# A state-space layer and a ternary feed-forward layer: loop written out, B projected in four column groups, B's broadcast loads issued by ScalarE

**Trace summary.** How to read it: one execution, slowest core, us unless ns; L and a number is a source line. 1 busy time by engine, 2 the same in 40 slices (tenths; PEclk the granted TensorE clock), 3 DMA queues, 4 the chain that set the end, 5 groups by cost and what they waited for, 6 DMA issues and landing times.

```text
span 2643.6 us, 48924 instructions
## 1 busy us (share of the span) xinstructions
PE 2482.4 (94%) x13442; PEld 2093.5 (79%) x13442; DVE 2207.8 (84%) x3743; ACT 2185.7 (83%) x4108; POOL 1993.7 (75%) x2184
## 2 busy tenths in 40 slices
PE   5678999999999999999999999999999999999987
PEld 4557888888888888888888888888888888887776
DVE  7999888897979879798897979889797988989631
ACT  4768889898988979888898988989898997989643
POOL 4777778777877877888787788878787887788632
PEclk7779999999999999999999999999999999999999
DMA  6542332333333333334233333334334333333332
GB/s 236 168 152 78 135 116 97 120 127 103 117 134 109 112 106 121 118 116 133 89 132 102 125 122 114 116 100 136 98 120 134 117 102 116 120 110 108 104 120 97
DMA packets 105502, 315.81 MB, mean 119 GB/s; under 512 B 11520, under 2 KB 28800, under 8 KB 104704
## 3 DMA queue, kind: packets, MB, share of 16 engines
q1 hardware_dynamic: 105152, 311.84, 35.0%
HBM read 294.49 MB, written 20.45 MB: 119 GB/s over the span
## 4 chain that ended last, share of the span: by engine, by line
PE 44%; DVE 22%; issue 15%; ACT 13%; POOL 5%; DVEq 1%; ACTq 0%; DMA 0%; POOLq 0%; SPq 0%
PE bank L1061 27%; DVE h L1331 12%; PE ysum L1097 7%; ACT decay L874 4%; POOL drive L638 3%; PE bank L1048 3%; PE bank L1025 2%; PE bank L1000 2%; DVE raw_a L1278 2%; PE bank L974 2%; ACT L704 2%; DVE bank L1211 2%; PE bank L1077 1%; DVE bank L1240 1%; DVE u L1211 1%
## 5 line engine op out<-in xcount | busy, mean ns | idle before, releaser
L1331 DVE TENSOR_TENSOR_SCAN h<-decay,state,drive 128x256 f32<-128x256 f32 x2048 | 1379.2, 732 | 196.7 <-ACT decay L874 138.0
L638 POOL TENSOR_TENSOR drive<-b_all,du 128x512 f32<-128x512 f32 x1024 | 1305.7, 1286 | 271.1 <-DVE h L1331 269.9
L874 ACT ACTIVATE decay<-delta,a_neg 128x256 f32<-128x256 f32 x2048 | 876.3, 467 | 162.2 <-DVE h L1331 158.2
L1097 PE MATMUL ysum<-ident,h 128*128 128x128 f32 x4096 | 536.7, 278 | 63.6 <-DVE h L1331 56.4
L1097 PEld LDWEIGHTS ysum<-ident,h 128*128 128x128 f32 x4096 | 479.1, 143 | 127.0 <-DVE h L1331 70.3
L1061 PE MATMUL bank<-b_hi,ring 128*128 128x512 f32 x1024 | 414.0, 404 | 22.7 <-DVE raw_a L1285 11.8
L1061 PE MATMUL bank<-a_hi,ring 128*128 128x512 f32 x1024 | 407.3, 398 | 10.7 <-DVE u L1211 9.8
L598 POOL TENSOR_TENSOR a_lo<-raw_a,a_hi 128x1024 fp32r<-128x1024 f32 x127 | 302.6, 2384 | 151.1 <-ACT a_hi L846 130.4
L1061 PE MATMUL bank<-b_lo,ring 128*128 128x512 f32 x1024 | 402.6, 393 | 0.0
L1061 PE MATMUL bank<-a_lo,ring 128*128 128x512 f32 x1024 | 400.1, 391 | 0.0
L1048 PE MATMUL bank<-fx,ring 128*128 128x512 f32 x1024 | 285.5, 414 | 16.0 <-DVEq L1268 6.2
(11 more groups left out here) (104 smaller groups left out, 3336.1 us busy)
## 6 DMA issues: line engine op xcount, KB each, us to landing
ring<-w_scratch SPq DMA_DIRECT2D x320, 512.0 KB, 3.3
b_all<-b_scratch SPq DMA_DIRECT2D x128, 512.0 KB, 4.3
ring<-w_scratch SPq DMA_DIRECT2D x64, 256.0 KB, 2.7
stage<-in_w_ffn SPq DMA_DIRECT2D x20, 512.0 KB, 5.8
w_scratch<-in_w_ffn SPq DMA_DIRECT2D x20, 512.0 KB, 4.2
xT<-in_x_t SPq DMA_DIRECT2D x32, 256.0 KB, 2.8
x_tok<-in_x SPq DMA_DIRECT2D x32, 256.0 KB, 3.7
xr_old<-xr_new SPq DMA_DIRECT2D x16, 512.0 KB, 4.3
```

The source lines that it names most:

```text
L638: nc.gpsimd.tensor_tensor(drive[:, j % PAIRS], b_all[:, st:st + 2, :], du[:, g:g + 1, :].broadcast_to([P, 2, T]), ALU.mult).then_inc(drive ...
L874: nc.scalar.activation(decay[decay_slot(t)][:, k], delta[:, g, :], ACT.Exp, scale=a_neg[:, g, st:st + 1]).then_inc(decay_done, 1)
L1097: mm = nc.tensor.matmul(ysum[:, g % 2, c, :], h[:, i % HS, k, c * P:(c + 1) * P], ident[:], start=(i % 8 == 0 and k == 0 and c == 0), stop ...
L1331: nc.vector.tensor_tensor_scan(h[:, i % HS, 2 * second + k, :], decay[decay_slot(t)][:, k], drive[:, j % PAIRS, k, :], state[:, b, g, st:s ...
```

**Old kernel.**

| | us |
|---|---|
| median of 3 runs | 2644.07 |
| lowest, highest | 2640.64, 2645.09 |
| the profiled execution, its own time | 2645.53 |
| the profiled execution, span | 2643.6 |
| TensorE (matmul) busy | 2482.4 (94%) |
| VectorE busy | 2207.8 (84%) |
| ScalarE busy | 2185.7 (83%) |
| GpSimd busy | 1993.7 (75%) |
| share of the chain that ended last: PE, DVE, issue, ACT, POOL | 44, 22, 15, 13, 5% |

**Computes.**

```python
def attn(x):                                     # W_in 256x1024, 512 channels, 16 states
    xh, z = split(x @ W_in + b_in)
    xh = silu(causal_conv1d(xh, conv_w, 4 taps) + conv_b)
    Bmat  = (xh @ W_x + b_x)[..., 16:]           # tokens x 16
    delta = softplus(xh @ W_dt + b_dt)           # tokens x 512
    def step(h, (d_t, b_t, u_t)):
        h = exp(d_t[:, :, None] * A) * h + d_t[:, :, None] * b_t[:, None, :] * u_t[:, :, None]
        return h, h.sum(-1)
    y = (scan(step) + xh * D) * silu(z)
    return y @ W_out + b_out

def ffn(x):                                      # ternary weights, 256 -> 1024 -> 1024 -> 1024 -> 256
    h = silu((x @ w1) * s1) * ((x @ w2) * s2)
    h = gelu((h @ h1) * s_h1)
    h = gelu((h @ h2) * s_h2)
    return (h @ w3) * s3

x = layernorm(x + attn(x))
x = layernorm(x + ffn(x))
```

**Change tried.** Three things change. The loop of every engine is written out, so that each wait has a constant, and the increments of the `..._passed` semaphores that stood beside some waits are gone. B's weights are padded from 16 to 32 columns, and the projection puts tokens 0 to 63, 64 to 127, and so on, into four groups of 32 partitions: 16 matmuls of 64 columns in place of 4 of 256; ScalarE's copy is 128 x 64 in place of 16 x 256, and the store takes four transfers. The eight loads of B in a period are issued by ScalarE in place of SyncE, up to three steps later than before.

```diff
 ACT_AT = {
+    ("LOAD_B", 0, 0): -5, ("LOAD_B", 0, 1): -3, ("LOAD_B", 0, 2): -1, ("LOAD_B", 0, 3): 1, 
+    ("LOAD_B", 1, 0): 27, ("LOAD_B", 1, 1): 29, ("LOAD_B", 1, 2): 31, ("LOAD_B", 1, 3): 33, 
 SP_AT = {
-    ("LOAD_XT", 0): -35, ("LOAD_XT", 1): 5, ("STORE_B", 0): -8, ("LOAD_B", 0, 0): -6, ("LOAD_B", 0, 1): -4, ("LOAD_B", 0, 2): -2,
-    ("LOAD_B", 0, 3): 0,
-    ("LOAD_X", 0): -40, ("STORE_B", 1): 26, ("LOAD_B", 1, 0): 26, ("LOAD_B", 1, 1): 27, ("LOAD_B", 1, 2): 28,
-    ("LOAD_B", 1, 3): 30, ("LOAD_X", 1): 0, "MOVE_X1": 111, "STORE": 167, ("REFILL", 0): 81, ("REFILL", 1): 92,
+    ("LOAD_XT", 0): -35, ("LOAD_XT", 1): 5, ("STORE_B", 0): -8, ("LOAD_X", 0): -40, ("STORE_B", 1): 26, ("LOAD_X", 1): 0, "MOVE_X1": 111, "STORE": 167, ("REFILL", 0): 81, ("REFILL", 1): 92,
...
-def for_periods(eng, period, begin=FIRST):
-    for p in range(begin, LOOP[0]):
-        period(p)
-    with eng.Fori(LOOP[0], LOOP[1]) as p:
-        period(p)
-    for p in range(LOOP[1], LAST + OVER + 1):
+def for_periods(period, begin=FIRST):
+    for p in range(begin, LAST + OVER + 1):
         period(p)
...
-        w_b = sb("w_b", [P, G, NS])
+        w_b = sb("w_b", [P, G, 2 * NS])
-        b_b = sb("b_b", [NS, 1])
+        b_b = sb("b_b", [P, 1])
-        b_rows = sb("b_rows", [NS, T])
+        b_rows = sb("b_rows", [P, T // 4])
...
                             for q in range(NQ):
                                 wait(sp, b_loaded[q], 16 * n)
-                                sp.sem_inc(sp_passed, 1)
                             wait_freed(sp, e, ("BR", b))
-                            sp.dma_start(b_scratch, b_rows[:]).then_inc(b_stored, 16)
-                            sp.wait_ge(b_stored, 16 * n + 16)
-                            sp.sem_inc(sp_passed, 1)
-                        for q in range(NQ):
-                            e = due(p, t, SP_AT["LOAD_B", b, q])
-                            if e is not None:
-                                n = 2 * e + b
-                                wait(sp, drive_done, 2 * STEPS * (n - 1) + 2 * ((G - 1) * NQ + q) + 2)
-                                sp.dma_start(b_all[:, q * Q:(q + 1) * Q, :],
-                                             b_scratch[q * Q:(q + 1) * Q, :]
-                                             .rearrange("(o n) t -> o n t", o=1).broadcast_to([P, Q, T])
-                                             ).then_inc(b_loaded[q], 16)
+                            for c in range(4):
+                                sp.dma_start(b_scratch[:, c * T // 4:(c + 1) * T // 4],
+                                             b_rows[2 * NS * c:2 * NS * c + NS, :]).then_inc(b_stored, 16)
...
             def take_b(e, b):
                 src = wait_full(act, e, ("BR", b))
-                wait(act, b_stored, 16 * (2 * e + b))
-                nc.scalar.activation(b_rows[:], src[:NS, 0:T], ACT.Identity, bias=b_b[:]
+                wait(act, b_stored, 64 * (2 * e + b))
+                nc.scalar.activation(b_rows[:], src[:, 0:T // 4], ACT.Identity, bias=b_b[:]
                                      ).then_inc(freed[BANK["BR", b]], 1)
+
+            def load_b(e, b, q):
+
+                n = 2 * e + b
+                act.wait_ge(b_stored, 64 * n + 64)
+                if not is_first(n):
+                    act.wait_ge(drive_done, 2 * STEPS * (n - 1) + 2 * ((G - 1) * NQ + q) + 2)
+                act.dma_start(b_all[:, q * Q:(q + 1) * Q, :],
+                              b_scratch[q * Q:(q + 1) * Q, :].rearrange("(o n) t -> o n t", o=1)
+                              .broadcast_to([P, Q, T])).then_inc(b_loaded[q], 16)
...
                     dst = claim(e, ("BR", b))
+
                     for k in range(G):
-                        mm = nc.tensor.matmul(dst[:NS, 0:T], w_b[:, k, :], u[:, b, k, :],
-                                              start=(k == 0), stop=(k == G - 1))
+                        for c in range(4):
+                            mm = nc.tensor.matmul(dst[2 * NS * c:2 * NS * (c + 1), 0:T // 4], w_b[:, k, :],
+                                                  u[:, b, k, c * T // 4:(c + 1) * T // 4],
+                                                  start=(k == 0), stop=(k == G - 1),
+                                                  tile_position=(0, 2 * NS * c), skip_group_check=True)
                     mm.then_inc(full[BANK["BR", b]], 1)
```

More of the change, by code:

```diff
@@ L136 @@
 OVER = max(age // PERIOD for age in AGES)
-LOOP = (OVER + 1, LAST + 1 + FIRST)
 ONCE = [(COUNT_AT[1], COUNT_BANK)]
@@ L374, in build @@
         o_stored = sem("o_stored")
[L375 to L379, removed]
         def chunk_width(c):
@@ L566, in period @@
                                 load_chunk(c)
-            for_periods(sp, period)
+            for_periods(period)
             sp.wait_ge(o_stored, 32 * (LAST + 1))
@@ L606, in save_state @@
                 pool.wait_ge(scanned, STEPS * Q * n + Q * i + Q)
-                pool.sem_inc(pool_passed, 1)
                 nc.gpsimd.tensor_copy(state[:, b, g, q * Q:(q + 1) * Q], h[:, i % HS, :, T - 1]).then_inc(saved, 1)
@@ L683, in period @@
                                 low_part(e, layer, k)
-            for_periods(pool, period)
+            for_periods(period)
         @block.scalar
@@ L695, in make_a @@
                 act.wait_ge(a_ready, 1)
-                act.sem_inc(act_passed, 1)
             act.wait_ge(consts_ready, 1)
@@ L895, in period @@
                             take_b(e, b)
+                        for q in range(NQ):
+                            e = due(p, t, ACT_AT["LOAD_B", b, q])
+                            if e is not None:
+                                load_b(e, b, q)
                         e = due(p, t, ACT_AT["ROOT", b])
@@ L941, in period @@
                 use_exp()
-            for_periods(act, period)
+            for_periods(period)
         @block.tensor
@@ L966, in project @@
                         pe.wait_ge(w_z_in if name == "PZ" else w_x_in, 16)
-                        pe.sem_inc(pe_passed, 1)
                     pe.wait_ge(xT_loaded, 16 * (2 * e + b) + 16)
-                    pe.sem_inc(pe_passed, 1)
                     dst = claim(e, key)
@@ L1160, in program @@
                 else:
-                    for_periods(pe, period, 1)
+                    for_periods(period, 1)
             program(0, 0)
@@ L1255, in residual @@
                 dve.wait_ge(norm_link, TB * n + TB)
-                dve.sem_inc(dve_passed, 1)
                 for c in range(TB):
@@ L1372, in period @@
                         make_flag()
-            for_periods(dve, period)
+            for_periods(period)
             dve.wait_ge(rs_ready2, LAST + 1)
@@ L1405 @@
         "w_in": rows_in(given["W_in"]), "w_dt": rows_in(given["W_dt"]), "w_out": rows_in(given["W_out"]),
-        "w_b": rows_in(given["W_x"])[:, :, NS:],
-        "b_b": given["b_x"][NS:].reshape(NS, 1),
+        "w_b": _np.pad(rows_in(given["W_x"])[:, :, NS:], ((0, 0), (0, 0), (0, NS))),
+        "b_b": _np.tile(_np.pad(given["b_x"][NS:], (0, NS)), 4).reshape(P, 1),
         "vectors": _np.concatenate([v.transpose(1, 0, 2).reshape(P, -1) for v in by_channel], axis=1),
```

**Forecast.** TensorE, busy about 152 of each 156 us, was taken to alternate as limit with VectorE's scan, which waits for decay, drive or TensorE. Sum: 2644 - 25 (loop) - 2 (copy) + 10 (loads) = 2627 us, range 2608 to 2655.

**Outcome.**

| | before | after |
|---|---|---|
| median of 4 runs, us | 2642.36 | 2623.16 |
| lowest, highest, us | 2639.59, 2645.09 | 2622.44, 2624.26 |
| the profiled execution, its own time, us | 2645.53 | 2623.44 |
| the profiled execution, span, us | 2643.6 | 2621.6 |

A forecast was written before the change was run, and what follows sets the result against it.

The forecast's parts named there:

- The loop, forecast -25 us: Writing out every engine's loop removes eleven jumps back, and written-out code runs as fast as loop code: -25 us.
- The forecast's price of a jump: At the end of each loop turn, the jump back was put at 2.3 us: 156.3 us periods against about 154.
- the one that took written-out periods to be as fast as periods in the loop: Half of each entering or leaving period (154.0, 154.1 us) is written-out code, so it was taken as equally fast.
- B's projection on TensorE: Matmul records of 379 ns become 32 with a quarter of the columns; they overlap, so no change on TensorE.
- ScalarE's copy, forecast 0.15 us shorter: ScalarE's 449 ns copy of B shortens by 0.15 us, 32 times: 5 us, a third on the path, -2 us.
- The loads on ScalarE, forecast +10 us: 128 load issues between ScalarE's decay instructions, at 326 ns each, cost 42 us of ScalarE; a quarter counts, +10 us.
- The quarter that the forecast let count: Share of the loads' 42 us counted, since the scan's 138 us of decay waits show ScalarE short only in stretches.
- Waits ahead of the loads, forecast as met: Waits before B's loads should mostly be met, as the loads lie four or five steps behind B's copy.

**Why the prediction was right in the main cause and wrong in three terms.**

The time came out inside the range, 4 us below the forecast of 2627 us, and for the main reason that was given: the jump back. The other terms were not all right, and part of the agreement is luck: the loop was taken to bring 5 us too much, and the loads were priced 10 us too high, and the two work against each other.

- **The loop, forecast -25 us: right in kind, some 5 us too large.** With the loop written out and B left alone, the kernel took 2623.31 us beside 2643.72 us, -20.4 us: all that the whole change brought (-19.2 us). With two periods in a turn, five jumps in place of eleven, it took 2628.77 us, and its trace shows 156.0 us for a period with a jump and 154.0 us for one without. The forecast's price of a jump, 2.3 us, stands for the kernel before: with its jump announced and nothing else changed, the same periods took 154.0 us in place of 156.3. The step that failed is the one that took written-out periods to be as fast as periods in the loop: fully written out, eleven middle periods took 154.6 us each, 0.5 us more than the 154.05 us that the forecast took from the two periods at the ends of the loop. So written-out code gives back some of what the jump took; why it does is not shown.
- **Why a jump costs time.** The runs point to the getting of the instructions behind it. With one more instruction at the head of each turn, which announces the jump, and nothing else changed, the kernel took 2620.77 us beside 2640.32 us: as fast as written-out code, with the loop, its compare and jump, and the register values all kept. Behind a jump VectorE had stood for 3.7 to 5.2 us, and then stood for 1.1 us. The Trainium skill, page "Runtime: NRT & Kernel Launch", section "Instruction fetch mechanics", states that instructions are fetched ahead only in sequence, and that a taken branch to a target outside the present window stalls the engine until the target's page has come by DMA. The traces agree for a jump that is not announced: 350 packets of instructions with eleven jumps, 297 with five, 221 with none. With the jump announced the stall is gone and 130 packets are left, so instructions do not come ahead in sequence only; there the measurement decides. No trace shows which engine's packets came late.
- **B's projection on TensorE, forecast "they overlap, so no change": wrong, without harm.** The 32 short records of one projection took 0.58 us, from 1069.37 us to the next group's start at 1069.95, where 8 long ones took 1.83 us (1076.62 to 1078.45). The forecast named the overlap and yet put what it saves at nothing; the overlap is the saving. The Trainium skill, page "TensorEngine Tiling (Array Packing)", section "Key Properties", states that different tiles can run in parallel; the traces agree, as the columns are the same in all and the time is less than a third. Over 32 projections that is 40 us of TensorE. Between the two written-out kernels, without and with the parts on B, its busy time fell by 34.2 us (2474.0 to 2439.8); the other 8.4 of the 42.7 us had gone with the loop.
- **Where that time went.** For the most part into TensorE's waits. With both kernels written out, 154 us of the middle held 151.4 us of busy TensorE without column groups and 149.4 us with them, while a period took 154.6 and 154.3 us. Two waits grew. The transposes of y that follow one of the projections now stood for ScalarE's copy of B, which had not moved forward with the projection; and the delta projection behind the other stood for VectorE to empty its bank of PSUM. These are TensorE's groups of instructions in the kernel with only the loop written out (columns: busy us, mean ns, idle us before them, and what ended it):

```profile
L1000 PE MATMUL bank<-u,w_dt 128*128 128x256 f32 x1024 | 236.9, 385 | 8.2 <-ACT u L735 6.2 <-DVE delta L1229 0.6
...
L1011 PE MATMUL bank<-ident,y_tok 128*128 128x128 f32 x256 | 38.9, 275 | 0.7 <-ACT y_tok L771 0.7
```

  and the same groups in the kernel after, with column groups:

```profile
L983 PE MATMUL bank<-u,w_dt 128*128 128x256 f32 x1024 | 239.3, 388 | 27.6 <-DVE raw_a L1258 18.5 <-ACT u L704 8.5 <-DVE delta L1210 0.6
L994 PE MATMUL bank<-ident,y_tok 128*128 128x128 f32 x256 | 39.3, 277 | 12.8 <-ACT b_rows L715 12.2 <-ACT y_tok L750 0.7
```

  The idle times grew by 19.4 and 12.1 us, 31.5 us in all. What is left is small: in the traces eleven middle periods took 2.5 us less with the parts on B (1697.7 and 1700.2 us), but the first of them began 2.8 us later (537.3 and 534.5 us), so nothing comes through at the end. So TensorE's own work is not what sets the period at those two places; the engines that feed it and empty its banks do. No run tried to move VectorE's or ScalarE's work forward to take up the gain, so whether it can be had stays open.
- **ScalarE's copy, forecast 0.15 us shorter: right.** It went from 449 to 308 ns. Its forecast worth of 2 us is too small for these runs to show.
- **The loads on ScalarE, forecast +10 us: wrong, there is no such cost.** The step that failed is the one that priced an issue on ScalarE with the 326 ns of its record. That record stands beside the engine's work, not between it. ScalarE's timeline in the kernel after:

```profile
1078.58 0.60 ACT L745 ACTIVATE bank<-sp_exp 128x512 f32<-128x512 f32 x1
1078.76 0.33 ACTq L724 DMA_DIRECT2D b_all<-b_scratch  x1
1079.12 0.61 ACT L746 ACTIVATE sp_ln<-sp_exp 128x512 f32<-128x512 f32 x1
1079.33 0.33 ACTq L724 DMA_DIRECT2D b_all<-b_scratch  x1
1079.63 0.82 ACT L697 ACTIVATE zs<-bank,vec 128x256 f32<-128x256 f32 x2
```

  The load is issued while the instruction before it still runs, and the next starts 0.06 us before that one's recorded end. With the loads back on SyncE, all else as changed, the kernel took 2621.87 us in place of 2623.16, intervals overlapping. The quarter that the forecast let count was taken from 138 us in which the scan waited for decay. At six of the eleven jumps it is the stop behind the jump that stands under that name, 27 of the 138 us; with the loop written out the row fell to about 103 us.
- **Waits ahead of the loads, forecast as met: right.** In the trace after, no load's wait is seen on ScalarE, and GpSimd waited for a load twice, 2.1 us in all.

The main cause of the measured outcome, then: eleven jumps back are gone. In the traces a middle period fell from 156.3 to 154.3 us, 2.0 us each; by the medians the kernel went from 2642.36 to 2623.16 us. The two parts on B neither helped nor hurt beside that. They are not harmless in every setting, though: with both of them in the kernel and the loop kept, it took 2722.74 us, 79 us more than before, all of it at the jump (9.4 us each in place of 2.3); announcing the jump in that kernel brought it to 2620.64 us. TensorE is where the two differ: it stood for 6.5 us at a jump in place of 0.7, waiting for nothing that the profile shows, and its granted clock then fell to 0.50, which made the 16 matmuls behind it 2.3 us longer. Why TensorE stands that much longer in one kernel than in another, nearly the same one, is not settled; which of the two parts on B does it was not tried either.

**What to carry to other kernels.**

When a long loop runs on several engines at once, lay a period without a jump beside one with a jump in the same trace: their difference is the price of the jump, and it can change by several times when the body changes, so it is looked up again after each edit. Announcing the jump removed it as well as writing the loop out did, without the larger program; in the two traces it cost 3.4 and about 1.2 us once, in the period that leaves the loop, so it pays where the turns are many. A wait behind a jump can stand under the name of an innocent engine, so look there before you make that engine faster. And where the busiest engine gets shorter work, look first at who would have to be ready earlier for it to count: here the engines beside TensorE were not.

**What the runs showed of the hardware that was not expected.**

- A jump back in a loop body of about 3,000 instructions over all engines (48,924 in the profiled execution, by its 16 tiles of tokens) cost 2.3 us of the period, and 9.4 us in a body with the projection of B in column groups and eight loads on ScalarE; with the jump announced, both were as good as none (154.0 and 153.9 us per period), but for 3.4 and 1.2 us once at the exit.
- Waits on a register's value and the arithmetic for them cost nothing in the period: 154.0 us with them and the jump announced, 154.6 us with constants and the loop written out.
- Where TensorE stood for some 2 us and then 4.5 us at a jump, its granted clock fell to 0.50 for some 3 to 10 us, at each of eleven jumps.
- Four column groups of 32 ran 32 matmul records of 64 columns in 0.58 us, 18 ns for one, while each record shows 219 ns.
- A load issued on ScalarE between two activations made no gap between them.
